# A graph layer and an expert layer on one core: block 8's sums ahead of block 9's, and five other changes of order

## The diff under test

Block 8's sums are made whole ahead of block 9's, where both blocks' rest parts came first; the first ranks stand between the two blocks and the first slots in block 9's last pass. Block 8's layernorm, turn and router come ahead of the first tile's turn, where they were inside the first `up`. `first_left` moves behind block 9's norm, and ScalarE's second W1 copy behind block 9's root. The load of W2 of expert 3 waits for the first gather, as that of expert 2 did. `last_ranks` moves from the third chunk of `up` 2 to the first. GpSimd issues the b2 gather of two tiles later ahead of a tile's store.

```diff
@@ -455,11 +455,10 @@
             with sp.If(slow == 0):
                 after_ring()
                 load_last()
-                sp.wait_ge(s("sums_half"), 1)
-                load_w2(3)
                 sp.wait_ge(rows_got[0], 16)
-                sp.wait_ge(s("sums_half"), 2)
-                load_w2(2)
+                for k in range(2):
+                    sp.wait_ge(s("sums_half"), k + 1)
+                    load_w2(3 - k)
                 for k in range(2):
                     sp.wait_ge(s("sums_late"), k + 1)
                     load_w2(1 - k)
@@ -546,9 +545,9 @@
                 for j in range(R1 + 2, R1 + LEAD):
                     gather_rows(j)
                 for j in range(R):
-                    store_result(j)
                     if j + 2 < R:
                         gather_b2(j + 2)
+                    store_result(j)
                     if j + R1 + LEAD < R:
                         gather_rows(j + R1 + LEAD)
 
@@ -762,17 +761,18 @@
                 act.wait_ge(s("w1_loaded"), 16 * NEXP)
                 act.wait_ge(s("experts_ready"), 1)
                 own = w1_copy(0)
-                later = w1_copy(1)
                 if fast:
                     root2(NT - 2)
                     keep_x1(NT - 2)
+                    xT2_copy(NT - 2)
+                    store_rows(NT - 2, "last_rows")
+                    parts_copy(NT - 2)
                 act.wait_ge(s("bias_added"), NT)
                 xs_evac(0)
                 if fast:
                     root2(NT - 1)
-                    xT2_copy(NT - 2)
-                    store_rows(NT - 2, "last_rows")
-                    parts_copy(NT - 2)
+                later = w1_copy(1)
+                if fast:
                     keep_x1(NT - 1)
                     xT2_copy(NT - 1)
                     store_rows(NT - 1, "last_rows")
@@ -1304,12 +1304,13 @@
                 two_counts(NT - 2)
                 first_units()
                 first_nodes()
-                first_left()
                 graph_out(NT - 2)
-                second_norm(NT - 2, c, lambda: xs_norm(0))
+                second_norm(NT - 2, c)
+                xs_norm(0)
                 graph_out(NT - 1)
                 second_norm(NT - 1, c)
                 xs_norm(1)
+                first_left()
                 choose(NT - 3, 1)
                 add_hot(NT - 3)
                 rest()
@@ -1645,10 +1646,6 @@
                         last = nc.tensor.transpose(bankC[:, c * P:(c + 1) * P], hid[:, c * P:(c + 1) * P], ident)
                     last.then_inc(s("h_turned"), 1)
 
-                def turn_eighth():
-                    pe.wait_ge(s("xs_out"), 1)
-                    second_turn(NT - 2)
-
                 def turn_ninth():
                     second_turn(NT - 1)
                     xs_turn(1)
@@ -1660,18 +1657,20 @@
 
                 pe.wait_ge(s("experts_ready"), 1)
                 if fast:
-                    warm(bankB, 2)
+                    second_turn(NT - 2)
+                    warm(bankB, 3)
+                    router(NT - 2)
                 xs_turn(0)
                 if fast:
                     warm(bankB, 3)
                 pe.wait_ge(s("w1_loaded"), 16 * NEXP)
                 if fast:
-                    up(0, 0, {0: turn_eighth, 1: lambda: router(NT - 2), 2: turn_ninth, 3: lambda: join(NT - 2)})
+                    up(0, 0, {2: turn_ninth, 3: lambda: join(NT - 2)})
                     up(1, 1, {0: lambda: router(NT - 1), 1: ninth_and_h, 2: lambda: xs_turn(2)})
                 else:
                     up(0, 0, {2: lambda: xs_turn(1)})
                     up(1, 1, {1: lambda: h_turn(0), 2: lambda: xs_turn(2)})
-                up(2, 0, {1: lambda: h_turn(1), 2: last_ranks})
+                up(2, 0, {0: last_ranks, 1: lambda: h_turn(1)})
                 pe.wait_ge(s("w2_loaded"), 16 * NEXP)
                 down(0, 0, last_slots)
                 down(1, 1)
@@ -1749,34 +1748,30 @@
                     two_counts(a)
                     pe.wait_ge(s("lhs_ready"), a + 2)
                     top = (NT - 1, 1)
-                    for d in reversed(range(NT)):
-                        partial(d, 0, range(1, 2), top)
-                        if d == NT - 2:
+                    for d in range(NT):
+                        last = partial(d, 0)
+                        if d == 1:
                             join(a - 2)
-                        if d == NT - HB - 2:
+                        if d == HB + 1:
                             second_turn(a - 1)
+                    last.then_inc(s("sums_done"), 1)
                     pe.wait_ge(s("x1_ready"), b - 1)
                     pe.wait_ge(s("lhs_ready"), b + 2)
+                    first_ranks()
                     for d in reversed(range(NT)):
                         last = partial(d, 1, range(1, 2), top)
                         if d in (6, 2):
                             last.then_inc(s("sums_half"), 1)
                         if d == NT - 2:
-                            first_ranks()
-                        if d == NT - 5:
                             router(a - 1)
-                    for d in reversed(range(NT)):
-                        last = partial(d, 0, range(1), top)
-                        if d == 0:
-                            last.then_inc(s("sums_done"), 1)
-                        if d == NT - 3:
-                            first_slots()
-                        if d == NT - 7:
+                        if d == 2:
                             join(a - 1)
                     for d in reversed(range(NT)):
                         last = partial(d, 1, range(1), top)
                         if d in (8, 4):
                             last.then_inc(s("sums_late"), 1)
+                        if d == 8:
+                            first_slots()
                     last.then_inc(s("sums_done"), 1)
                 pe.wait_ge(s("b1_ready"), 1)
                 for i in range(NT - 2):
```

## What the kernel has to compute

```python
def gnn(x, wc, wn, bias, src, dst):                 # on the layernorm of x
    alpha, beta = x @ wc, x @ wn
    sums = segment_sum(beta[dst], src, num_segments=1250)
    counts = segment_sum(ones, src, num_segments=1250)
    return alpha + sums / counts[:, None] + bias
x = x + gnn(layernorm(x), ...)
def ffn(xt, Wr, br, W1, b1, W2, b2):                # on the layernorm of the new x
    probs = softmax(xt @ Wr + br); G = max(probs); idx = argmax(probs)
    h1 = relu(einsum('nh,ehf->nef', xt, W1) + b1)
    eo = einsum('nef,efh->neh', h1, W2) + b2
    return G[:, None] * eo[n, idx]
x = x + ffn(layernorm(x), ...)
```

## Where the time went without the edit

| | |
|---|---|
| median of 3 runs | 325.65 us (325.61 to 325.88) |
| profiled execution, its own time | 326.67 us |
| its span | 324.7 us |
| TensorE busy | 310.6 us, 96% |
| TensorE weight loads | 171.9 us, 53% |
| VectorE busy | 219.0 us, 67% |
| ScalarE busy | 200.2 us, 62% |
| GpSimd busy | 68.6 us, 21% |
| granted TensorE clock, mean | 0.996 of full speed |

### Profiler output for the unedited kernel

The page is one execution under the profiler, slowest core; times in us unless marked ns, Lnnn a source line. Parts: engine busy times, 40 slices in busy tenths (PEclk is TensorE's granted clock), DMA queues, the critical chain, the costliest instruction groups (busy, mean ns, idle before and its releaser), DMA issues.

```text
span 324.7 us, 7386 instructions
## 1 busy us (share of the span) xinstructions
PE 310.6 (96%) x2009; PEld 171.9 (53%) x2010; DVE 219.0 (67%) x823; ACT 200.2 (62%) x547; POOL 68.6 (21%) x67
## 2 busy tenths in 40 slices
PE   7999999999999999999999999999999999999991
PEld 3556666666666665677767773333333333333330
DVE  3999999999999994065556776466664444444440
ACT  3988797797797797653345454685535555555520
POOL 1210000000000000950000020016585444333322
PEclk9999999999999999999999999999999999999998
DMA  7950089600000000095051068605344223111110
GB/s 220 359 150 0 2 286 389 230 0 0 0 0 0 0 1 2 6 377 201 34 193 36 32 194 283 238 3 177 122 147 130 87 84 98 54 65 53 62 53 7
DMA packets 16922, 35.54 MB, mean 109 GB/s; under 512 B 1798, under 2 KB 2602, under 8 KB 16894
## 3 DMA queue, kind: packets, MB, share of 16 engines
q1 hardware_dynamic: 11694, 21.77, 19.2%
q0 software_dynamic: 3616, 10.61, 10.6%
q10 hardware_dynamic: 1584, 2.84, 2.3%
HBM read 30.01 MB, written 6.30 MB: 112 GB/s over the span
## 4 chain that ended last, share of the span: by engine, by line
PE 74%; DVE 8%; issue 3%; DMA 2%; POOL 1%; DVEq 0%; ACT 0%; POOLq 0%; ACTq 0%
PE bankA L1488 14%; PE bankA L1607 12%; PE bankB L1607 12%; PE bankA L1425 9%; PE bankB L1450 8%; PE bankC L1469 8%; DVE ring L915 3%; PE bankC L1645 2%; PE bankT L1598 2%; PE bankT L1515 1%; PE bankR L1408 1%; DMA w2x<-in_L_ffn_b,exp_row 1%; PE bankR L1523 1%; DMA mid<-node_rows,node_i 1%; PE bankA L1719 1%
## 5 line engine op out<-in xcount | busy, mean ns | idle before, releaser
L915 DVE TENSOR_SCALAR ring<-tabs,lists 128x280 bf16<-128x280 f16 x330 | 79.3, 284 | 1.1
L602 ACT ACTIVATE ring<-tabs,lane_half 128x128 bf16<-128x128 f16 x208 | 65.8, 394 | 0.1
L1488 PE MATMUL bankA<-beta,lhs 128*128 128x512 f32 x200 | 53.9, 408 | 0.0
L1425 PE MATMUL bankA<-ring 128*128 128x280 bf16 (+27 forms) x603 | 46.3, 228 | 0.7 <-DVE ring L915 0.6
L1607 PE MATMUL bankA<-w2x,part 128*64 x96 | 43.5, 593 | 0.8 <-DVE w2x L1175 0.8
L1609 PE MATMUL bankA<-w2x,part 128*64 128x512 f32 x96 | 43.5, 593 | 0.0
L1425 PEld LDWEIGHTS bankA<-ring 128*128 128x128 bf16 x603 | 40.2, 97 | 3.9 <-DVE ring L915 1.2
L1488 PEld LDWEIGHTS bankA<-beta,lhs 128*128 128x128 f32 x200 | 35.4, 189 | 6.6 <-issue 0.2
L753 ACT COPY w2x<-w_sb 128x2048 f32 x13 | 24.8, 1907 | 21.9 <-PE bankB L1609 16.1
L744 ACT ACTIVATE part<-bankC,b1T 128x64 f32<-128x64 f32 x96 | 21.2, 327 | 26.3 <-PE bankC L1645 25.4
L1450 PE MATMUL bankB<-w_graph,xT 128*128 128x512 f32 x80 | 37.0, 605 | 0.0
(11 more groups left out here) (234 smaller groups left out, 480.4 us busy)
## 6 DMA issues: line engine op xcount, KB each, us to landing
w_sb<-in_L_ffn_W SPq DMA_DIRECT2D x8, 1024.0 KB, 10.0
w2x<-in_L_ffn_W SPq DMA_DIRECT2D x8, 1024.0 KB, 11.7
node_rows<-w2x ACTq DMA_DIRECT2D x10, 257.0 KB, 3.2
w2x<-in_x SPq DMA_DIRECT2D x9, 256.0 KB, 7.5
w_graph<-in_L_gnn_wn SPq DMA_DIRECT2D x4, 256.0 KB, 5.1
w_graph<-in_L_gnn_wc SPq DMA_DIRECT2D x1, 1024.0 KB, 7.1
tabs<-tables POOLq DMA_DIRECT2D x1, 380.0 KB, 6.7
bias_b<-in_L_gnn_bias POOLq DMA_DIRECT2D x1, 256.0 KB, 5.5
```

The source lines that it names most:

```text
L602: last = nc.scalar.activation(ring[:, r, 0:P], iota16[:, 0:P], ACT.Sign, scale=-1.0, bias=lane_half[:, bass.ds(i * TPC + r, 1)])
L915: last = V.tensor_scalar(ring[:, r, P:OH], iota16[:, :], key[:, bass.ds(i * TPC + r, 1)], 1.0 if r in on_act else 2.0, ALU.is_equal, ALU.mult)
L1425: last = mm(bankA[q][:, col:col + n], ring[:, r, 0:P], ring[:, r, P + k0:P + k0 + n], start=start, stop=True, skip_group_check=True)
L1488: last = mm(bankA[par][:, :], lhs[:, par, d, :], beta[:, a, d, :], start=(d, a) == first, stop=True, skip_group_check=True)
```

## On the chip

Slower: a run takes 0.86% more time than it did.

The changed kernel takes 328.29 us (median of four runs, 328.01 to 329.65) where the kernel before takes 325.63 in the same job: ratio 1.0086, 95% interval 1.0061 to 1.0111. The profiled execution was the longest of the four, 329.65 us with a span of 327.8; the three others had spans of 326.2 to 326.5.

What follows compares the result with a forecast made beforehand. TensorE was taken to set the time, through its idle between the last graph sums and the fourth down projection. A front loss of about 1.4 us and a gain of about 1.45 nearly cancel: 325.5 us, range 324.2 to 327.0.

Steps and rivals of the forecast that it cites:

- a loss in front: Up to the second up projection: first up projection about 2.2 us later, about 1.0 given back, perhaps 0.2 added; net 1.4.
- a gain behind: From the last slots to the fourth down projection: 0.55 us of TensorE waiting and 0.9 us of idle go; about 1.45.
- the wait for W2: Ahead of W2's first reader: no wait counted, since the four loads should end just ahead of that reader.
- The four W2 loads should still end near 212 us, just ahead of their first reader.: W2 loads behind the first gather: the last lands near 212 us, in time for its first reader.
- this way to slower: At the first down projection: W2's four megabytes land late and hold it as well, giving about 327 us.
- the least likely case: Whole kernel slower by over 0.2%: chance 0.27, against 0.38 for within 0.2% and 0.35 for faster.
- Block 8's turn and router: In the first up projection: both leave it and fall into the wait, giving back about 1.0 us together.
- The 0.2 us for ScalarE's second W1 copy: Ahead of the second up projection: the copy, now behind block 9's root, may cost another 0.2 us.
- Both gains: Earlier last ranks remove 0.55 us of waiting for last slots; the earlier b2 gather gives 0.9 us before the fourth down projection.

## Afterwards

### Why the prediction was wrong

The forecast was 325.5 us, a loss in front of about 1.4 and a gain behind of about 1.45 that nearly cancel; the time was 328.29. The term that carries the miss is the wait for W2, which the forecast put at nothing.

**The main cause: W2 arrives too late.** The change puts all four of the late 1 MB loads of W2 behind the first gather, and its order of sums makes that gather land later. The last load then landed at 215.14 us, ScalarE, free at 211.57, waited 3.68 us to start its first W2 copy, and TensorE stood 2.30 us ahead of the first down projection. With the load of one expert put ahead of the gather again, and all else of the change kept, the kernel took 325.97 us beside 326.18 of the kernel before (ratio 0.9993, where the whole change has 1.0086): that one order, behind the later gather, accounts for about 3.0 us. It bought nothing: the gather took 3.58 us with that load behind it and 3.59 with the load ahead.

**The step that failed: "The four W2 loads should still end near 212 us, just ahead of their first reader."** Before the change, three loads stood behind the gather: it landed at 195.5, the last was issued at 196.5 and took 13.0 us, so they needed 14.0 us in all. The trace before says of the issues of these loads, and of the times to landing:

```profile
L434 SPq DMA_DIRECT2D w2x<-in_L_ffn_W x4: 380/446/507, 187.9 to 196.5; - x4
...
DMA to landing us min/median/max: 3.1/6.9/13.0
```

I gave four loads hardly more than that, 14.3 us, behind a gather I had myself moved 2.2 us. A fourth megabyte needs about 2.8 us more at the 367 to 390 GB/s that the trace before shows from 199 to 207 us, so the sum to be had from that trace was 195.5 + 2.2 + 14.0 + 2.8, or 214.5 us. With that load order alone, in the kernel before, the four ended 17.0 us behind the gather; in the changed kernel it was 17.9 (197.26 to 215.14). Three amounts thus make up the 5.6 us by which the last landing moved: 1.8 us of later gather, 3.0 us of a fourth load (17.0 less 14.0), and 0.8 us in which the loads were slow to start (17.9 less 17.0, unrounded). The forecast named this way to slower and priced it at 327 us, but took slower for the least likely case, with a chance of 0.27.

**Why neither half explains it alone.** That load order by itself, in the kernel before, cost 0.4 us: ScalarE waited 1.60 us for W2, yet most of that lay in time in which TensorE still had its third up projection to do, and TensorE's own waits were 0.22 and 0.72 us. With one load ahead again, the later gather left ScalarE a wait of 0.51. Together they passed the slack. In the changed kernel with filler matmuls in TensorE's wait, so that the clock plays no part, the last load landed 3.0 us later than with the load order alone (215.06 against 212.11), and the second down projection started 3.0 us later too (222.24 against 219.28).

**Why the loads were slow to start is open.** In the changed kernel, block 8's layernorm is done sooner and ScalarE stores its rows at 196.57 us, 0.15 us after the issue of the third gather began; before, that store went out at 199.47. The third gather took 7.5 us from issue to landing, where it took 5.8 before and 5.1 with the load order alone. The DMA queues of the changed kernel from 199 to 201 us (queue, packets, MB, share of 16 engines):

```profile
q0 software_dynamic: 61, 0.21, 38.4%
q1 hardware_dynamic: 25, 0.05, 24.8%
q10 hardware_dynamic: 23, 0.04, 4.9%
```

The W2 loads (q1) moved 0.05 MB in these two microseconds, the gathers (q0) 0.21. At the same distance from the gather, with the load order alone, q1 moved 0.43 MB from 197 to 199. That the row store is what held the third gather, and so the loads, is read from the order of times; no run took it away by itself. How long single issues take does not decide it: with the filler matmuls, the second and third issue behind the gather took 0.67 and 0.51 us instead of 1.64 and 0.97, the fourth 3.86 instead of 1.55, and the last load again landed 17.9 us behind the gather. The Trainium skill, "DMA: Bandwidth & Descriptors", section "Queues, rings and completion order", says that each DMA engine takes turns between its queues, a packet at a time. The trace agrees so far as packets of three queues share these two microseconds; but the engines were busy for 0.68 of them only, and the loads' 25 packets took 24.8% of the time, where 372 took 96.7% from 203 to 205 us, so taking turns does not by itself account for the slow start.

**The front loss was smaller than forecast.** The first gather was to be some 2.2 us later and came 1.8 later; the first up projection started at 199.47 instead of 197.71 us. Block 8's turn and router, out of that projection, gave back 1.2 of it, where 1.0 was forecast: the last pair of matmuls of the third up projection started at 214.40 instead of 213.88, 0.5 us later than before (0.7 later than in the kernel before with only the two gaining parts, the earlier last ranks and the earlier b2 gather, 213.67). The 0.2 us for ScalarE's second W1 copy did not show: TensorE has no wait ahead of the second up projection. The forecast had 1.4 us net. In timed runs, the change with one load ahead again lies 1.3 us above the two gaining parts alone; its trace has 0.75 us of that by the end of the third up projection (214.42 against 213.67), and 0.38 more is a wait for ScalarE's second W2 copy. So it is in part luck that this kernel came out about even with the kernel before, as the forecast's two terms had it: the front cost less, and W2 still cost something.

**Both gains came.** Last ranks two chunks earlier and the b2 gather ahead of the store were to give 1.45 us; these two alone took the kernel from 326.18 to 324.72 us, 1.5 us with an interval of 1.0 to 2.1. No run parts the two. By the trace of that run, the 0.55 us that TensorE waited for the last slots are gone, the b2 gather that the fourth down projection needs is issued at 227.70 instead of 231.03 us, and the 0.75 us that this projection waited for VectorE's W2 copy are gone as well. In the changed kernel the idle time of the stretch that ends with the fourth down projection fell from 1.55 us to 0.74.

**The low clock is not the cause.** Behind the 2.30 us of idle TensorE, the granted clock was 0.50 from 217.5 to 220.5 us, the lower of its two levels (1.2 of 2.4 GHz), and the first half of the first down projection ran at about half pace (0.84 us for a pair of matmuls instead of 0.43). Eight filler matmuls in that idle time kept the clock at 1.00, and the second down projection started 0.47 us sooner only, since it then waited 1.02 us for ScalarE's second W2 copy. The time was 328.44 us, with an interval that overlaps the change's. Whether the other executions of the changed kernel had that slow stretch is not shown: their mean granted clock was 0.993 to 0.998, where the profiled one, 1.3 us longer or more, had 0.987.

### What to carry to other kernels

When a load is put behind an event, write down three times from the trace before: when that event ends, how long the loads already behind it take to land, and when their reader is ready for them. Add the new load's bytes at the rate that the trace shows, and any delay that the same change gives the event; here that sum, 214.5 us, passed the reader, which was ready at 210.9 us before and at 211.6 after, by about three microseconds, and two moves that cost 0.4 and about 1.3 us apart cost about 4.2 together (2.7 net, and 1.5 of gains that they ate). Bundled changes of order are best timed in parts: two of these parts gained 1.5 us by themselves.

### What the runs showed that I had not expected

- The issue of a 1 MB load takes SyncE 0.38 to 0.51 us in the kernel before. Single issues took up to 1.64 us in the changed kernel, 1.87 with the load order alone, 1.92 with one load ahead again and 3.86 with the filler matmuls. The last landing did not follow them: 17.9 us behind the gather both with 1.64 and with 3.86.
- A matmul stretch at the lower clock can cost much less than it looks: 3.34 us for four pairs of matmuls instead of 1.72, but only 0.47 us at the next wait, since TensorE had been ahead of ScalarE's copy.
- Within a chain of ScalarE work, one late input moved everything behind it: two copies of 1.9 us, nine activations and a table load of 1.28 us stood between the last W2 load and the second down projection, 7.0 us in all (215.14 to 222.16).
